# Moving one exponential ahead of a copy on ScalarE, one row maximum ahead of a copy on VectorE, and one scan to another place

### What does this kernel compute?

```python
def wkv(time_decay, time_first, k, v):
    w = -jnp.exp(time_decay); u = time_first
    def step(carry, kv):
        p, q, o = carry
        ...
        no2 = jnp.maximum(o + w, kt)
        A2 = jnp.exp(o + w - no2); B2 = jnp.exp(kt - no2)
        return ((A2 * p + B2 * vt, A2 * q + B2, no2), out)

def _L1_xattn_ref(input_Q, input_K, input_V, Wq, bq, Wk, bk, Wv, bv, Wo):
    B, S, D, H, DK = (4, 256, 128, 16, 64)
    Q = _proj(input_Q, Wq, bq); K = _proj(input_K, Wk, bk); V = _proj(input_V, Wv, bv)
    scores = jnp.einsum('bhqd,bhkd->bhqk', Q, K) / np.sqrt(DK).astype(np.float32)
    attn = jax.nn.softmax(scores, axis=-1)
    context = jnp.einsum('bhqk,bhkd->bhqd', attn, V)
    context = context.transpose(0, 2, 1, 3).reshape(input_Q.shape[0], -1, H * DK)
    return jnp.einsum('bse,de->bsd', context, Wo)
...
x = _layernorm(x + _L1_xattn_ref(x, ctx_1024, ctx_1024, ...), axis=-1)
```

### What does the change do?

In ScalarE's `pair`, the exponential of head 0 of tile 2 was issued after the copy of tile 1's transposed probabilities, and is now issued before it, as for the other tiles. In VectorE's `pair`, the row maximum that this exponential needs is issued before the copy of tile 1 and no longer after it; the other three maxima stay behind it. `rec_value_sum` moves from between the two halves of the closing layer norm to the end of the last pair; the layer norm's code is otherwise the same, now through the helper `layer_norm`.

```diff
@@ ScalarE, cross_attention, pair(j)
                     for t in range(TT):
                         nj, nt = (j, t + 1) if t + 1 < TT else (j + 1, 0)
-                        if t != 1 and nj < PAIRS:
+                        if nj < PAIRS:
                             exps(nj, nt, 0)
                         if t == 0 and j:
                             keep_context(j - 1, 1)
                         act.wait_ge(cT_ps, it * (NS * PAIRS) + j * NS + 2 * t + 2)
                         copy(cprobT[:, 2 * (t % 2) + 1, :], bank(5)).then_inc(cT_odd, 1)
-                        if t == 1:
-                            exps(nj, nt, 0)
@@ VectorE, cross_attention, pair(j)
                     turned(j, 0)
                     if j:
                         add_head(j - 1, 0)
+                    row_max_ahead(j, 0, 0)
                     dve.drain()
                     turned(j, 1)
-                    for t in range(QT):
-                        for h in range(2):
-                            row_max_ahead(j, t, h)
+                    row_max_ahead(j, 0, 1)
+                    for h in range(2):
+                        row_max_ahead(j, 1, h)
                     if j:
                         add_head(j - 1, 1)
@@
                     if j == PAIRS - 2 and more_groups:
                         rec_exponents(it + 1, 1)
+                    if j == PAIRS - 1 and more_groups:
+                        rec_value_sum(it + 1)
+
@@
-                add_last(0)
-                moments(X1, 0).then_inc(var_ready, 1)
-                if more_groups:
-                    rec_value_sum(it + 1)
-                add_last(1)
-                moments(X1, 1).then_inc(var_ready, 1)
-                for seq in range(GROUP):
-                    dve.wait_ge(rstd_ready, it * (LNS * GROUP) + 4 * GROUP + seq + 1)
-                    normalised(X1, X, seq).then_inc(layer_done, 1)
+                layer_norm(it, 5, add_last, X1, X, layer_done)
```

### What did one profiled run look like?

One profiled execution on the slowest core, in us unless ns is written; L12 is line 12 of the kernel. 1 busy time (PEld: TensorE's weight loads), 2 busy tenths in 40 slices (PEclk: granted clock), 3 DMA queues, 4 the chain that ended last, 5 costly groups with the idle time before them and its releaser, 6 DMA issues.

```text
span 1235.1 us, 23847 instructions
## 1 busy us (share of the span) xinstructions
PE 1096.6 (89%) x8477; PEld 728.5 (59%) x8477; DVE 747.3 (61%) x2046; ACT 709.9 (57%) x1913; POOL 154.0 (12%) x272
## 2 busy tenths in 40 slices
PE   2889999997889998999798999899889999899967
PEld 1664685554766477555486458555567648755536
DVE  5542575889644266789854248578964416667761
ACT  3361586775545077777565238667645607777724
POOL 4320120001120021000202012000022002200000
PEclk9799999999889999999799999999979999999968
DMA  7400000000000000000000000000000000000000
GB/s 228 124 1 1 1 1 1 2 27 1 1 11 1 0 1 1 1 28 1 2 1 11 1 1 0 1 2 27 2 1 10 1 1 1 0 1 2 2 1 9
DMA packets 21061, 15.59 MB, mean 13 GB/s; under 512 B 871, under 2 KB 18644, under 8 KB 20956
## 3 DMA queue, kind: packets, MB, share of 16 engines
q1 hardware_dynamic: 20956, 14.24, 3.9%
HBM read 13.18 MB, written 1.05 MB: 12 GB/s over the span
## 4 chain that ended last, share of the span: by engine, by line
issue 53%; PE 33%; DVE 4%; POOL 4%; ACT 3%; POOLq 2%; SPq 1%; DVEq 0%; DMA 0%; ACTq 0%
PE ps L711 9%; PE ps L784 4%; PE ps L743 3%; PE ps L749 3%; PE ps L804 2%; PE ps L792 2%; POOL rstd L1440 2%; PE ps L612 1%; PE ps L724 1%; PE ps L780 1%; PE ps L645 1%; POOLq L1439 1%; PE ps L695 1%; SPq L439 1%; DVE lg_nmax L1725 1%
## 5 line engine op out<-in xcount | busy, mean ns | idle before, releaser
L1081 ACT ACTIVATE arena<-ps 128x256 f32<-128x256 f32 (+2 forms) x336 | 176.5, 535 | 122.9 <-PE ps L881 46.0
L1272 ACT ACTIVATE arena<-ps,nmax 128x512 f32<-128x512 f32 x256 | 174.3, 684 | 40.1 <-DVE nmax L1875 39.7
L1875 DVE TENSOR_REDUCE nmax<-ps 128x1 f32<-128x512 f32 x256 | 161.1, 683 | 15.2 <-PE ps L865 14.9
L881 PEld LDWEIGHTS ps<-ident,arena 64*128 64x128 f32 x2048 | 80.2, 139 | 87.3 <-ACT arena L1272 53.3
L1880 DVE COPY arena<-ps 128x512 f32<-128x512 f32 x128 | 88.0, 688 | 63.2 <-PE ps L881 62.6
L711 PE MATMUL ps<-big,w1a 128*128 128x512 f32 x256 | 117.3, 604 | 0.0
L881 PE MATMUL ps<-ident,arena 64*128 64x64 f32 x2048 | 93.7, 228 | 20.6 <-DVE arena L1880 10.5
L1241 ACT ACTIVATE arena<-ps,snm 128x136 f32<-128x136 f32 x256 | 91.8, 375 | 5.6 <-DVE snm L1805 5.6
L1438 POOL TENSOR_TENSOR vare<-mv,eps_ln 128x2 f32<-128x2 f32 x64 | 13.5, 210 | 598.6 <-DVE mv L1551 598.0
L1884 DVE SCALAR_TENSOR_TENSOR X<-ps,rinv,X 128x128 f32<-128x128 f32 x256 | 72.7, 344 | 17.3 <-PE ps L905 16.4
L711 PEld LDWEIGHTS ps<-big,w1a 128*128 128x128 f32 x256 | 46.3, 189 | 57.5 <-issue 56.5
(11 more groups left out here) (343 smaller groups left out, 2101.6 us busy)
## 6 DMA issues: line engine op xcount, KB each, us to landing
ctx<-in_ctx_dram SPq DMA_DIRECT2D x4, 512.0 KB, 4.1
w1a<-in_L_ffn_W_dram SPq DMA_DIRECT2D x1, 2048.0 KB, 9.5
w1b<-in_L_ffn_W_dram SPq DMA_DIRECT2D x1, 2048.0 KB, 12.0
w2b<-in_L_ffn_W_dram SPq DMA_DIRECT2D x8, 256.0 KB, 6.9
X<-in_x_dram SPq DMA_DIRECT2D x4, 256.0 KB, 3.0
out_dram<-Y SPq DMA_DIRECT2D x4, 256.0 KB, 2.4
arena<-in_L_xattn_Wq_dram SPq DMA_DIRECT2D x1, 512.0 KB
arena<-in_L_xattn_Wk_dram SPq DMA_DIRECT2D x1, 512.0 KB
```

What stands on the lines that cost most here:

```text
L881: last = pe.transpose(ps[:, 4 + u, o:o + DK], cprob[r, 2 * (t % 2) + h, k * P:(k + 1) * P], ident[r, r])
L1081: return act.activation(dst, src, ACT.Copy)
L1272: act.activation(cprob[:, 2 * (t % 2) + h, :], bank(2 * (t % 2) + h), ACT.Exp, bias=nmax[:, s:s + 1], accum_out=rsum[:, j % 2, s:s + 1]).t ...
L1875: dve.tensor_reduce(nmax[:, s:s + 1], bank(s % 4), AX.X, ALU.max, negate=True)\
```

### What were the times without the change?

| what | value |
|---|---|
| median of 3 runs | 1237.46 us (1236.81 to 1238.24) |
| the profiled execution, its time / its span | 1236.81 us / 1235.1 us |
| TensorE busy | 1096.6 us, 89% |
| VectorE busy | 747.3 us, 61% |
| ScalarE busy | 709.9 us, 57% |
| GpSimd busy | 154.0 us, 12% |
| exponentials L1272, 256 of them | 174.3 us, mean 684 ns |
| row maxima L1875, 256 of them | 161.1 us, mean 683 ns |
| window 500 to 600 us: TensorE / VectorE / ScalarE busy | 93.24 / 83.27 / 72.73 us |
| granted TensorE clock in that window | 0.99 |
| start of the same exponential (tile 2, head 0) in pairs 3 and 4 of group 1 | 538.74 and 551.25 us |

### Did it help?

The kernel now needs 0.69% more time.

The changed kernel takes 1245.16 us (median of 6 runs, 1243.62 to 1250.38), the kernel before beside it 1237.13 us (6 runs, 1235.87 to 1238.63). The ratio is 1.0069, 95% interval 1.0053 to 1.0085: 8 us slower. The direction is the forecast one.

A forecast was written before the change was run, and what follows sets the result against it. The prediction took TensorE, waiting for tile 1's copies, to bound the cross attention. It summed 24 us for 28 pairs, 1.6 us for four first pairs and -2.5 us for the scan to +23 us: 1260 us, range 1246 to 1273.

The forecast's parts named there:

- The direction: Whole kernel: the change makes it slower, by 23 us; chances slower 0.88, same 0.05, faster 0.07.
- TensorE is what a pair's length hangs on: Cross attention pairs: TensorE, the fullest engine, sets the pace; removing ScalarE's 0.73 us wait for the maximum gains nothing.
- The forecast's other side: Cross attention: if ScalarE's order sets the pair's length, 0.73 us is saved in 32 pairs, about 1212 us; faster 0.07.
- TensorE's product with the values starts 1.2 us late in each pair: Each pair: ScalarE's later copy of tile 1 delays the values by 1.2 us; after tile 3 some 0.85 us stays.
- 28 pairs cost this, and the four first pairs 0.4 us each: Cross attention: 28 pairs at 0.85 us make 24 us, four first pairs at 0.4 us make 1.6 us.
- The scan's move gives 2.5 us: Closing layer norm: GpSimd finishes the numerator earlier, so the 0.82 us wait for rstd goes in three groups, -2.5 us.

### Why the prediction had the direction right and the size wrong

The main cause of the slowdown is ScalarE's order. The copy of tile 1's transposed probabilities, on which TensorE's next step waits, now stands behind an exponential that itself waits for VectorE. With both orders in the pairs and the scan in its old place the kernel took 1247.2 us beside 1235.75 us, ratio 1.0089; with the scan's move alone it was unchanged (ratio 0.9995). With VectorE's half alone it was unchanged too (0.9995), and with ScalarE's half alone 41 us slower (1276.85 us, ratio 1.0332). The two halves do not add up: VectorE's early maximum is what keeps the cost of ScalarE's order at 11 us instead of 41.

Point by point:

- **TensorE is what a pair's length hangs on, and filling ScalarE's wait for the maximum gains nothing.** Right. The forecast's other side, about 1212 us because ScalarE's wait is filled, did not show anywhere: in the changed kernel TensorE got a new wait of 0.94 us for ScalarE's copy.
- **TensorE's product with the values starts 1.2 us late in each pair, 0.35 us of it comes back at tile 3, 0.85 us stays.** Mechanism right, sizes a little off: 1.01 us late, 0.30 back, 0.71 stays. The forecast had added up durations with rounded gaps (maximum at 549.69, copy ending near 551.8); against the pair's own start the maximum began at 549.61 and the copy ended at 551.60.
- **28 pairs cost this, and the four first pairs 0.4 us each, since the rest of every pair is a chain on TensorE that keeps the shift.** This is the step that failed. Only 19 pairs paid in full. The first pair of a group cost nothing. Counted from 0, pairs 5, 6 and 7 of the first three groups, between which VectorE works on the next group's recurrence, cost 0, 0.17 and -0.13 us (-0.38 once). In the last group, which has no such work, the same three pairs cost 0.71 to 0.74 us each. With the new order in pair 7 alone, that pair too cost -0.14, -0.14 and -0.38 us in the first three groups and 0.72 us in the last. That contrast shows where it went. 24 + 1.6 = 25.6 us were forecast for the pairs, 13.4 us were measured. Of the 12.2 us missing, 28 x 0.14 = 3.9 are the smaller cost per pair, the nine absorbing pairs give 9 x 0.71 = 6.4, and the first pairs 1.6; the rest is rounding and small differences of the absorbing pairs.

How VectorE absorbs it is seen in pair 5 of group 1. Before:

```profile
565.43 1.12 DVE L1884 SCALAR_TENSOR_TENSOR X<-ps,rinv,X 128x128 f32<-128x128 f32 x4
566.46 1.11 DVE L1556 TENSOR_SCALAR NHAT<-X,mv,rstd 128x128 f32<-128x128 f32 x4
567.48 0.69 DVE L1880 COPY arena<-ps 128x512 f32<-128x512 f32 x1
```

and in the changed kernel:

```profile
568.65 1.12 DVE L1882 SCALAR_TENSOR_TENSOR X<-ps,rinv,X 128x128 f32<-128x128 f32 x4
569.68 1.11 DVE L1554 TENSOR_SCALAR NHAT<-X,mv,rstd 128x128 f32<-128x128 f32 x4
570.71 0.68 DVE L1878 COPY arena<-ps 128x512 f32<-128x512 f32 x1
```

The recurrence's normalisation stands ahead of VectorE's copy of tile 2. The transposes that this copy reads were done at 565.12 + 0.71 = 565.83 before, so they lay there for 1.65 us. In the changed kernel they are done at 570.19, and the copy follows 0.5 us later. The 1.01 us by which TensorE comes late was slack here; the pair's length was set by VectorE's queue, which the change did not lengthen. Pairs 6 and 7 carry other work of the recurrence in the same place; they were not followed instruction by instruction.

- **The scan's move gives 2.5 us.** Direction right in the trace, four times too large. It gave about 0.2 us in each of three groups; with this move alone the kernel took 1234.56 us beside 1235.75 us, no difference beyond the noise. The two scans now run beside a product of GpSimd, and both engines take longer (scans 2.30 us for 1.24, product 1.73 us for 1.27), and the scan stands ahead of VectorE's last sums. The Trainium skill, page "GPSIMD Engine Reference", section "Specifications", says that GpSimd's SBUF interfaces are shared with VectorE and contend with its instructions that have two SBUF inputs; the scan has two, and these durations agree, though the first of the two scans was hardly longer (0.69 us for 0.66, the second 1.69 for 0.67).
- **Not in the sum at all: the granted clock.** The changed kernel's profiled run had 0.974 over its span against 0.962. 1.63 us of the difference stand at the last values of the last group, 16 matmuls that ran at the low level of 1.2 GHz before and at 2.4 GHz after. In group 0 these matmuls ran mostly low in both kernels (3.37 and 3.30 us). In groups 1 and 2 they became faster too (1.95 us for 3.00 and 3.68), but that gave next to nothing: with both orders in the pairs and the scan in its old place TensorE's next work came only 0.02 and 0.14 us earlier, because VectorE waited 1.61 us there for GpSimd's rstd in the layer norm behind them. Another 4.2 us lie in five stretches whose code is unchanged, 1.45 of them before any changed instruction runs; in each of the five the granted clock was higher after (0.97 for 0.96 in the first, 0.82 for 0.78 in the last), and TensorE was busy for 681.0 us instead of 686.3 with the same matmuls. That low stretch at a group's last values goes with pair 7's order: with the new order there (three kernels, one profile of each) it fell on 3 of 12 groups, with the old one (four kernels: the one before, the scan's move alone, VectorE's order alone, and the new order in pairs 0 to 6 alone) on 13 of 16, and with ScalarE's order alone on none of 4. It was not worth a measurable time: with pair 7 alone in the new order the kernel took 1235.58 us beside 1235.77 us. Why the clock was higher over the 4.2 us was not shown. With both orders in the pairs and the scan in its old place nearly all of it was missing (775.5 us in these stretches, 775.9 before, 771.7 in the changed kernel). The clock also differs from run to run of one kernel: the changed kernel's one run at clock 0.962 had a span of 1248.6 us, its eight others at 0.971 to 0.974 one of 1241.8 to 1244.6 us. The Trainium skill, page "TensorE: Matmul & The Clock Gate", section "What's actually happening", says that the clock gate has two settings only, and that one kernel's count of matmuls at the low one varies from run to run; the 1.95 us of the 16 matmuls at a granted clock of 1.00 and the 3.68 us at 0.50, and the spread of the runs, agree.

So the pairs were forecast at 25.6 us and gave 13.4, the scan's move was forecast at -2.5 and gave about -0.6, and the clock, not forecast, took about 6 us off the profiled run: 13.4 - 0.8 - 1.6 - 4.2 = 6.8 us of span, where the last three terms are the ends of the first three groups, the end of the last, and the unchanged stretches. Of the 16 us between the forecast of +23 and this, 12.2 are the pairs and 5.8 the clock; against them stand 1.7 us, since the ends of the first three groups gave 0.8 us and not 2.5. The pairs and the ends alone would have put the kernel near 1237.1 + 12.6 = 1249.7 us, an estimate from these terms; it took the clock as well to bring it under 1246 us.

### What carries over to other kernels?

A copy that releases the engine which sets the pace belongs ahead of work that nobody waits for yet, even if the engine then idles at a later wait; an idle gap on an engine off the path is no gain to be filled. When one delay is multiplied by a number of repetitions, look at each kind of repetition by itself first: where another queue already sets the length, as in the pairs that carry extra work, the delay costs nothing. Take the delay from shifts against the repetition's own start.

### What did the runs show of the hardware beyond what was expected?

Two scans of 128x256 took 1.24 us by themselves and 2.30 us beside a 128x512 product of GpSimd, which itself went from 1.27 to 1.73 us. Nearly all of VectorE's share fell on the second scan, 1.69 us instead of 0.67. A small reordering on other engines went with whether 16 matmuls at the end of a group ran at the low level of TensorE's clock, 1.95 or 3.0 to 3.7 us, although TensorE's matmuls and their order were the same. The same kernel's time moved between 1232.45 and 1238.67 us over 13 runs, at granted clocks of 0.962 to 0.971.
